# ScalarE makes the second half of a tile's weighted corners in a deformable-convolution pipeline on one Trainium2 core

## The chip, the cores and the metric

The kernel runs on one core of a Trainium2 chip. Times are device microseconds (us) of one launch. Each run of a kernel is one time; the number that counts is the median of several. The kernel before has a median of 26,714.42 us over 3 runs (26,697.99 to 26,716.61).

## The reference, cut to what matters

The program is four layers over a float32 image batch: a deformable 3x3 convolution (8 images of 64x64 pixels, 256 channels), a vector-quantisation step with 1024 codes, a linear attention, and an attention over one scalar feature per pixel. The change lies in the first layer:

```python
# per pixel, 8 groups of 32 channels, 9 points in each group: 72 points
def corner(xi, yi, wgt):
    idx = clip(yi) * Wp + clip(xi)
    return take(xg, idx) * (wgt * valid)
samp = corner(x0, y0, (1-wx)*(1-wy)) + corner(x0+1, y0, wx*(1-wy)) \
     + corner(x0, y0+1, (1-wx)*wy)   + corner(x0+1, y0+1, wx*wy)
out  = sum over the 9 points of samp * softmax(mask)     # per group
x1   = x + out @ w_out + b_out
```

So each pixel needs 72 gathered quads (4 corners x 32 channels), each corner times its own scalar weight, and then a sum over 9 points x 4 corners for each of the 256 channels.

## The kernel before, in words

**Tiles and buffers.** An image has 32 tiles of 128 pixels (one pixel to a partition); 8 images make 256 tiles. For each image a table lies in memory with, at every position, the quad of its four corners. For each tile, `offsets_in` (L619, SyncE) loads `win`: 72 table indices and 288 corner weights per pixel. GpSimd (`pair`, L644) then issues 72 indirect DMAs for the tile, one for each point (L652), each of which gathers a 128-float quad for each of the 128 pixels into `gath[:, slot, k, :]`. There are two slots, used by even and odd tiles.

**The sum of a tile** is cut into steps that `schedule` (L277) places between other work, in the same order on every engine. `sum_a` waits until the 72 gathers have landed and multiplies the first 36 quads in place by their weights (`products`, L1445, one VectorE instruction at L1449). `sum_b` reduces them to 128 channels (`added`, L1453, one reduction at L1456), and multiplies the other 36. `sum_c` reduces those and raises `samp_ready`. Then TensorE transposes the result, ScalarE copies it (L862), TensorE applies the output weights and VectorE's `tail` (L1473) adds the residual.

**Who waits for whom.** GpSimd starts the gathers of tile n when `win` of its slot has been loaded (L648) and when the sum of tile n-2, which used the same slot of `gath`, is done (`samp_ready`, L649). `win` of a slot is reloaded as soon as both products of the tile have been made (L620). So one tile is being gathered while the one before is being summed.

**What stands beside the tiles.** While image b is sampled, the same engines do the later layers of image b-1 and prepare the table and offsets of image b+1. Over the 32 tiles the other work goes through stages: quantisation (tiles 0 to 7, `vq_*`), maxima of the keys (8 to 11, `kmax_*`), the linear attention (12 to 19, `qkv_*`, with table entries), its output (20, 21), preparation (22, 23), the last attention with the offsets of the next image (24 to 31, `att_*` and `ln_*`). A tile has four places, q = 0 to 3, where a piece of the sum goes: `sum_a`, `sum_b`, `sum_c`, `tail`. Image 0 has no later layers beside it, image 7 no next image, and after tile 255 the later layers of image 7 run alone.

In the last attention, for instance, every engine has for each q: `att_a` (ScalarE makes four exponentials of 1024 columns, L800, VectorE multiplies and sums each, L1254), a piece of the offsets (`ln_a`, `ln_b`, `ln_d`, `ln_e`; `ln_a` is a convolution of 18 VectorE steps, L1327 and L1324), the piece of the sum, then `att_b` (ScalarE copies at L807 and takes an exponential at L809, and VectorE gates with it at L1269 to L1276). An engine runs its list strictly in order. Only at L862 (`sum_c`) did ScalarE have a part in the sum.

Of the kernel before, what the change touches and what calls it, by code (L numbers as in the profile page):

```python
# [21 lines left out]
ACT = mybir.ActivationFunctionType  # L22
# [10 lines left out]
GC = C // G  # L33
GK = G * K2
# [69 lines left out]
HK = GK // 2  # L104
# [5 lines left out]
def build(nc, t, out):  # L110
    ctx = ExitStack()

    def sb(name, shape, dt=F32):
        return ctx.enter_context(nc.sbuf_tensor(name, shape, dt))
# [4 lines left out]
    def sem(name):  # L119
        return ctx.enter_context(nc.semaphore(name))  # L120

    def at(k, n=P):
        return bass.ds(k, n)

    with ctx:
# [51 lines left out]
        gath = sb("gath", [P, 2, GK, QUAD])  # L177
        img0 = gath[:, :, :, :].rearrange("p s k q -> p (s k q)")[:, 0:CH * N].rearrange("p (h n) -> p h n", h=CH)
        win = sb("win", [P, 2, NW])
        wts = win[:, :, GK:NW].rearrange("p s (k a) -> p s k a", a=4)  # L180
# [56 lines left out]
        def scores_of(q):  # L237
# [8 lines left out]

        CREDITS = {
            "sync": {},
            "vector": {"f_stat": 1, "tab_evac": 2, "c_own": 4, "samp_ready": 2, "x1_ready": 1, "big_free": 1, "vq_sc": 2,
                       "vq_diag": 2, "km_red": 1, "q_sub": 1, "q_acc": 1, "o_upd": 1, "l_red": 1, "a_ttr": 2,  # L250
                       "a_out": 1, "xp_rel": 2, "tab_free": 2, "x1_free": 1, "off_stored": 1, "out_free": 1},
            "scalar": {"f_applied": 1, "q_ev": 1, "q_T": 1, "l_ev": 1},
# [2 lines left out]
        names = """held in_parts e2st setup_dve setup_pe setup_act  # L255
            f_loadA f_loadB f_stat f_applied conv_own cvT ln_own ln_var ln_root ln_scale ln_done lnT gelu proj
            w_y w_done offst off_stored staged tab_mm tab_evac tab0 tab1 tab_free
            of0 of1 lm mexp w_own gath00 gath01 gath10 gath11 c_own samp_ready sampT sT_ready so
            x1_ready x1st xr_ld x1_free st1_done
            emb_ld big_free xp0 xp1 xp_rel xst st_done  # L260
            vq_gt vq_sq vq_mm vq_x2 vq_sc vq_own vq_diag vq_bc vq_hot vq_q vq_upd
# [5 lines left out]
        S = {n: sem(n) for n in names}  # L267
        block = ctx.enter_context(nc.Block())

        def hold(eng):  # L270

            eng.sem_inc(S["held"], 1)
# [250 lines left out]
        def _(sp):  # L523
# [93 lines left out]
                sp.sem_inc(S["off_stored"], 1)  # L617

            def offsets_in(n, slot, half):  # L619
                sp.wait_ge(S["c_own"], n * 2 + 2)  # L620
                hold(sp)
                sp.dma_start(win[:, slot, :], samp_d[at(n, 1), :, :].rearrange("o p n -> p (o n)"))\
                    .then_inc(S[f"of{slot}"], 16)
# [6 lines left out]
            def tail(n, b, tile):  # L630
# [5 lines left out]
            schedule(sp, dict(setup=setup, post_start=post_start, first_chunk=first_chunk, chunk_in=chunk_in,  # L636
                              chunk_out=chunk_out, att_b=att_b, f_stats_in=f_stats_in, f_apply=f_apply,
                              table_b=table_b, ln_e=ln_e, offsets_in=offsets_in, tile_loads=tile_loads,
                              tail=tail), period=2)

# [42 lines left out]
        def _(act):  # L683
# [171 lines left out]
            def ln_e(fi, s, first=False):  # L855
                c = fi * CHUNKS + s
                act.wait_ge(S["lm"], c + 1)
                act.activation(lb, lb, ACT.Exp).then_inc(S["mexp"], 1)

            def sum_c(n, slot):  # L860
                act.wait_ge(S["sampT"], n + 1)
                act.activation(sT[:, :, :], psS[:, 0, :, :], ACT.Copy).then_inc(S["sT_ready"], 1)  # L862
# [1 line left out]
            schedule(act, dict(setup=setup, norm=norm, vq_a=vq_a, kmax_a=kmax_a, kmax_end=kmax_end, qkv_a=qkv_a,  # L864
                               qkv_b=qkv_b, qkv_c=qkv_c, pre_a=pre_a, att_a=att_a, att_b=att_b, f_apply=f_apply,
                               first_apply=first_apply,
                               table_a=table_a, ln_b=ln_b, ln_c=ln_c, ln_d=ln_d, ln_e=ln_e,
                               sum_c=sum_c))


# [204 lines left out]
        def _(dve):  # L1075
# [369 lines left out]
            def products(n, slot, j):  # L1445

                k = slice(j * HK, (j + 1) * HK)
                quads = gath[:, slot, k, :].rearrange("p k (a c) -> p (k a) c", c=GC)
                dve.tensor_tensor(quads, quads,  # L1449
                                  wts[:, slot, k, :].rearrange("p k a -> p (k a)").unsqueeze(2)  # L1450
                                  .broadcast_to([P, HK * 4, GC]), ALU.mult).then_inc(S["c_own"], 1)

            def added(n, slot, j):  # L1453

                dve.wait_ge(S["c_own"], n * 2 + j + 5)
                return dve.tensor_reduce(  # L1456
                    samp[:, j * P:(j + 1) * P].rearrange("p (g c) -> p g c", g=G // 2),
                    gath[:, slot, j * HK:(j + 1) * HK, :].rearrange("p (g k) (a c) -> p g c (k a)", g=G // 2, c=GC),
                    AX.X, ALU.add)

            def sum_a(n, slot, half, part, turn):
                dve.wait_ge(S[f"of{slot}"], (half + 1) * 16)
                dve.wait_ge(S[f"gath{part}{slot}"], (turn + 1) * (GK * 16))
                products(n, slot, 0)

            def sum_b(n, slot):
                added(n, slot, 0)
                products(n, slot, 1)

            def sum_c(n, slot):  # L1470
                added(n, slot, 1).then_inc(S["samp_ready"], 1)

            def tail(n, b, tile):  # L1473
# [3 lines left out]
                for h in range(CH):  # L1477
# [7 lines left out]
                               qkv_b=qkv_b, qkv_c=qkv_c, ctx_end=ctx_end, out_b=out_b, pre_b=pre_b, pre_end=pre_end,  # L1485
                               att_a=att_a, att_b=att_b, post_end=post_end, first_stats=first_stats, f_stats=f_stats, table_b=table_b,
                               ln_a=ln_a, ln_b=ln_b, ln_c=ln_c, ln_e=ln_e, sum_a=sum_a, sum_b=sum_b,
                               sum_c=sum_c, tail=tail))

# [37 lines left out]
```

## Time and profile before

| | |
|---|---|
| median of 3 runs | 26,714.42 us |
| the profiled execution: its time | 26,731.34 us |
| its span, first to last instruction | 26,729.5 us |
| GpSimd (POOL) busy | 19,744.2 us, 74% |
| VectorE (DVE) busy | 13,116.9 us, 49% |
| TensorE (PE) busy | 8,251.8 us, 31% |
| ScalarE (ACT) busy | 3,739.6 us, 14% |
| DMA engines | 72 GB/s on average, 16.3% of their time for the gathers' queue, 7.8% for SyncE's |

The profile is one execution. A page of it has the busy time of each engine, the chain of work that ended last (followed back from the last instruction through what released each step), and the costliest groups of instructions with their mean duration and the idle time in front of them. The trace behind the page can be asked for a stretch of time, instruction by instruction, or for the waits of one engine.

### The profile page before, as it was taken

To read this page: it belongs to the slowest core of one execution; us is meant where nothing else is said; L and a number is where in the kernel's file an instruction comes from. 1 tells how busy PE (TensorE), PEld (TensorE's weight loads), DVE (VectorE), ACT (ScalarE), POOL (GpSimd) and SP (SyncE) were. 2 spreads that over 40 slices of the span, in tenths; PEclk is the share of its full clock that TensorE was granted. 3 is DMA by queue.
4 is the path that set the end of the run, shared out by engine and by line. 5 is a ranking of instruction groups with operands and counts; after the bars stand their busy time and mean duration, and the time that the engine had idled before them with its cause. 6 is when DMAs were issued, how large, how long until landed. Compare 5 with 4: busy or idle time off the path is not lost.

```text
span 26729.5 us, 136638 instructions
## 1 busy us (share of the span) xinstructions
PE 8251.8 (31%) x30664; PEld 5800.4 (22%) x30664; DVE 13116.9 (49%) x14606; ACT 3739.6 (14%) x7541; POOL 19744.2 (74%) x18436
## 2 busy tenths in 40 slices
PE   2001132431424223341333314243142422323055
PEld 2001121321313112221222212132131311211033
DVE  4323553357534664346643475345753466433454
ACT  1000000113000220003100130011300022000214
POOL 5777777777777777777777777777777777777720
PEclk6555566665656556665666656666565655655576
DMA  2222222222222222222222222222222222222211
GB/s 78 60 67 75 58 73 72 74 88 72 69 74 80 79 75 72 73 85 71 76 73 71 87 69 74 72 75 87 72 69 74 80 79 72 65 60 73 61 43 36
DMA packets 1064967, 1912.49 MB, mean 72 GB/s; under 512 B 328689, under 2 KB 567537, under 8 KB 1064562
## 3 DMA queue, kind: packets, MB, share of 16 engines
q0 software_dynamic: 589824, 1209.14, 16.3%
q1 hardware_dynamic: 474738, 699.17, 7.8%
q14 instruction: 300, 2.46, 0.0%
q8 instruction: 105, 1.72, 0.0%
HBM read 1582.98 MB, written 324.01 MB: 71 GB/s over the span
## 4 chain that ended last, share of the span: by engine, by line
POOL 73%; issue 22%; PE 2%; DVE 1%; ACT 0%; DMA 0%; POOLq 0%; SPq 0%; ACTq 0%; DVEq 0%
POOL gath L652 73%; PE psP L874 1%; PE psF L874 1%; PE psM L874 0%; ACT wx L800 0%; DVE i L1134 0%; DVE big L1127 0%; DVE m L1131 0%; ACT R L695 0%; PE psO L874 0%; DVE wx L1254 0%; DVE samp L1456 0%; POOLq L649 0%; ACT R L762 0%; PE psO L977 0%
## 5 line engine op out<-in xcount | busy, mean ns | idle before, releaser
L652 POOL DMA_INDIRECT gath<-table,win x18432 | 19744.0, 1071 | 5833.5 <-issue 5833.5
L1449 DVE TENSOR_TENSOR gath<-gath,win 128x4608 f32<-128x4608 f32 x512 | 2536.7, 4954 | 8840.0 <-DMA gath<-table,win 8840.0
L1456 DVE TENSOR_REDUCE samp<-gath 128x128 f32<-128x4608 f32 x512 | 4064.6, 7939 | 3.2
L800 ACT ACTIVATE wx<-big,nb,x1c 128x1024 f32<-128x1024 f32 x1024 | 1259.6, 1231 | 2499.4 <-DVE dn L1254 2474.4
L1254 DVE CUSTOM_DVE_ANT_0 wx<-wx,big 128x1024 f32<-128x1024 f32 x1024 | 1244.8, 1224 | 428.6 <-ACT wx L800 380.2
L874 PE MATMUL psF<-w_in,stg 128*128 128x256 f32 x4352 | 1253.9, 455 | 264.3 <-ACT stg L832 243.1
L1060 PE MATMUL psS<-cst,samp 128*128 128x128 f32 x512 | 144.6, 376 | 3675.0 <-DVE samp L1456 3674.6
L874 PE MATMUL psP<-wx,R 128*128 128x256 f32 x3072 | 1172.0, 538 | 154.3 <-ACT R L695 138.9
L874 PE MATMUL psM<-big 128*128 128x128 f32 x8192 | 1161.5, 310 | 168.6 <-DVE big L1146 168.6
L874 PEld LDWEIGHTS psM<-big 128*128 128x128 f32 x8192 | 1136.6, 224 | 257.3 <-DVE big L1146 195.8
L874 PEld LDWEIGHTS psF<-w_in,stg 128*128 128x128 f32 x4352 | 997.6, 234 | 510.3 <-issue 293.1
L862 ACT ACTIVATE sT<-psS 128x256 f32<-128x256 f32 x256 | 98.3, 384 | 6965.3 <-PE psS L1060 6958.0
L1013 PE MATMUL psP<-cst,R 128*128 128x128 f32 x512 | 218.5, 428 | 2734.3 <-DVE R L1276 2690.8
L874 PE MATMUL psO<-R,cst 128*128 128x128 f32 x512 | 166.6, 419 | 2782.9 <-DVE R L1139 2782.9
L977 PE MATMUL psO<-cst,R 128*128 128x128 f32 x512 | 145.7, 379 | 2412.7 <-DVE R L1198 2412.7
L1060 PEld LDWEIGHTS psS<-cst,samp 128*128 128x128 f32 x512 | 65.6, 175 | 3768.8 <-issue 3206.3
L874 PE MATMUL psP<-R,wx 128*128 128x512 f32 x512 | 361.5, 871 | 1689.4 <-DVE km L1164 1394.9
L695 ACT ACTIVATE R<-xp,nrmP 128x128 f32<-128x128 f32 (+1 forms) x1792 | 859.8, 529 | 80.5 <-PE psP L874 36.0
L874 PEld LDWEIGHTS psP<-wx,R 128*128 128x128 f32 x3072 | 767.4, 267 | 426.0 <-ACT R L695 156.6
L1304 DVE SCALAR_TENSOR_TENSOR R<-bin_bc,cst,psF 128x256 f32<-128x256 f32 x952 | 410.5, 477 | 822.0 <-PE psF L874 821.9
L718 ACT ACTIVATE x2c<-psO 128x1 f32<-128x1 f32 x256 | 43.9, 171 | 4990.7 <-PE psP L874 3613.2
L874 PEld LDWEIGHTS psO<-R,cst 128*128 128x128 f32 x512 | 103.5, 252 | 2874.9 <-DVE R L1139 2874.9
(172 smaller groups left out, 14092.6 us busy)
## 6 DMA issues: line engine op xcount, KB each, us to landing
gath<-table,win POOLq DMA_INDIRECT x18432
xp<-x SPq DMA_DIRECT2D x384, 512.0 KB, 4.2
table<-R SPq DMA_DIRECT2D x238, 512.0 KB, 2.9
x<-xp SPq DMA_DIRECT2D x128, 512.0 KB, 2.9
R<-in_xT SPq DMA_DIRECT2D x112, 512.0 KB, 5.3
sampling<-wout SPq DMA_DIRECT2D x64, 720.0 KB, 3.6
win<-sampling SPq DMA_DIRECT2D x256, 180.0 KB, 2.4
xr<-in_xT SPq DMA_DIRECT2D x256, 128.0 KB
```

The source lines that it names most:

```text
L652: pool.indirect_dma_start(gath[:, slot, k, :], None, table[:, :], bass.IndirectOffsetOnAxis(ap=win[:, slot, k:k + 1].bitcast(U32), axis=0))\
L695: last = act.activation(dst(h), src(h), ACT.Identity, bias=nrm[kind][:, 9, h:h + 1], scale=nrm[kind][:, 8, h:h + 1])
L800: act.activation(ex[:, j % 2, :], x02[:, 0, j * 1024:(j + 1) * 1024], ACT.Exp, bias=nb[:, 2, at(s * QT + q, 1)], scale=x1c[:, at(s * QT + ...
L862: act.activation(sT[:, :, :], psS[:, 0, :, :], ACT.Copy).then_inc(S["sT_ready"], 1)
L874: return pe.matmul(dst, lhsT, rhs, start=first, stop=last)
L977: ins = pe.transpose(psO[:, 0, h * P:(h + 1) * P], qn[:, h * P:(h + 1) * P], ident)
L1013: pe.transpose(psP[:, 0, k], gt[:, h, :], ident)
L1060: ins = pe.transpose(psS[:, 0, h, :], samp[:, h * P:(h + 1) * P], ident)
L1254: dve.tensor_tensor_reduce(ex[:, j % 2, :], ex[:, j % 2, :], x02[:, 1, j * 1024:(j + 1) * 1024], 1.0, 0.0, ALU.mult, ALU.add, dn[:, 1, j:j ...
L1304: ins = dve.scalar_tensor_tensor((tabt0 if first else tabt)[:, slot, :, a, :], bin_bc[:, :].rearrange("p (g c) -> p g c", g=G), valid[:, a ...
L1449: dve.tensor_tensor(quads, quads, wts[:, slot, k, :].rearrange("p k a -> p (k a)").unsqueeze(2) .broadcast_to([P, HK * 4, GC]), ALU.mult). ...
L1456: return dve.tensor_reduce(samp[:, j * P:(j + 1) * P].rearrange("p (g c) -> p g c", g=G // 2), gath[:, slot, j * HK:(j + 1) * HK, :].rearr ...
```

## The change

The first half of a tile's products stays one VectorE instruction. The second half (36 quads, 4 corners each) is made by ScalarE: 144 activations of 128x32, each a copy scaled by one weight column, in a new step `sum_a` of ScalarE at the same place of the order. It waits for the tile's `win` and gathers as VectorE does, and its last activation raises a new semaphore `c_act`. VectorE's second reduction waits for that, its first one for its own products. `win` is reloaded when the tile's sum is done (`samp_ready`), no longer when the products are.

```diff
-            "vector": {... "c_own": 4, "samp_ready": 2, ...
+            "vector": {... "c_own": 2, "samp_ready": 2, ...
 
             def offsets_in(n, slot, half):
-                sp.wait_ge(S["c_own"], n * 2 + 2)
+                sp.wait_ge(S["samp_ready"], n + 1)
 
+            def sum_a(n, slot, half, part, turn):          # ScalarE
+                act.wait_ge(S[f"of{slot}"], (half + 1) * 16)
+                act.wait_ge(S[f"gath{part}{slot}"], (turn + 1) * (GK * 16))
+                hold(act)
+                for k in range(HK, GK):
+                    for a in range(4):
+                        corner = gath[:, slot, k, a * GC:(a + 1) * GC]
+                        ins = act.activation(corner, corner, ACT.Copy, scale=wts[:, slot, k, a:a + 1])
+                ins.then_inc(S["c_act"], 1)
 
             def added(n, slot, j):                         # VectorE
-                dve.wait_ge(S["c_own"], n * 2 + j + 5)
+                if j:
+                    dve.wait_ge(S["c_act"], n + 1)
+                else:
+                    dve.wait_ge(S["c_own"], n + 3)
 
             def sum_b(n, slot):                            # VectorE
                 added(n, slot, 0)
-                products(n, slot, 1)
```

HK is 36, GK 72 and GC 32. The credits are the values that the semaphores start with.

## Rows read from the trace of the kernel before

**Rows 1.** The page's chain that ended last: shares of the span by engine.

```profile
POOL 73%; issue 22%; PE 2%; DVE 1%; ACT 0%; DMA 0%; POOLq 0%; SPq 0%; ACTq 0%; DVEq 0%
```

**Rows 2.** The page's costliest groups: busy us, mean ns | idle before, releaser.

```profile
L652 POOL DMA_INDIRECT gath<-table,win x18432 | 19744.0, 1071 | 5833.5 <-issue 5833.5
L1449 DVE TENSOR_TENSOR gath<-gath,win 128x4608 f32<-128x4608 f32 x512 | 2536.7, 4954 | 8840.0 <-DMA gath<-table,win 8840.0
L1456 DVE TENSOR_REDUCE samp<-gath 128x128 f32<-128x4608 f32 x512 | 4064.6, 7939 | 3.2
```

**Rows 3.** POOL's waits, 300 to 25,500 us: waited for, total us, times, longest us.

```profile
POOL gath L652 <- issue: 5580.0, 18310, 0.3
```

**Rows 4.** Timeline, all engines, at one tile's sum: start us, us, instruction [idle before].

```profile
1010.51 4.96 DVE L1449 TENSOR_TENSOR gath<-gath,win 128x4608 f32<-128x4608 f32 x1 [67.55 <-DMA gath<-table,win]
1011.63 4.65 POOL L652 DMA_INDIRECT gath<-table,win  x1 [0.31 <-issue]
...
1016.59 0.94 POOL L652 DMA_INDIRECT gath<-table,win  x1 [0.30 <-issue]
...
1023.27 4.95 DVE L1449 TENSOR_TENSOR gath<-gath,win 128x4608 f32<-128x4608 f32 x1
1024.08 4.95 POOL L652 DMA_INDIRECT gath<-table,win  x1 [0.30 <-issue]
```

**Rows 5.** ACT's groups by shape: busy us, mean ns | idle before.

```profile
L695 ACT ACTIVATE R<-xp,nrmP 128x128 f32<-128x128 f32 x1536 | 666.7, 483 | 13.7 <-issue 5.7 <-DVE nrmP L1113 5.1 <-DMA xp<-x 1.9
L695 ACT ACTIVATE R<-xp,nrmP 128x512 f32<-128x512 f32 x256 | 193.1, 804 | 66.7 <-PE psP L874 36.0 <-DMA xp<-x 24.9 <-DVE nrmP L1113 5.7
...
L851 ACT ACTIVATE R<-psF,cols 128x512 f32<-128x512 f32 x126 | 91.2, 773 | 12.0 <-PE psF L1043 11.4
...
L786 ACT ACTIVATE big<-psP,b 128x512 f32<-128x512 f32 x64 | 44.0, 687 | 1196.0 <-PE psM L874 1196.0
```

**Rows 6.** Timeline of ACT in the last attention of image 1's stretch.

```profile
6161.65 0.88 ACT L695 ACTIVATE R<-xp,nrmP 128x128 f32<-128x128 f32 x2
...
6210.86 0.36 ACT L807 ACTIVATE R<-psP 128x256 f32<-128x256 f32 x1
```

**Rows 7.** Timeline of DVE over the same tile, from its products to the next tile's.

```profile
6132.57 4.96 DVE L1449 TENSOR_TENSOR gath<-gath,win 128x4608 f32<-128x4608 f32 x1 [14.94 <-DMA gath<-table,win]
6137.45 0.15 DVE L1269 TENSOR_SCALAR gate<-gex 128x1 f32<-128x1 f32 x1
...
6169.50 7.98 DVE L1456 TENSOR_REDUCE samp<-gath 128x128 f32<-128x4608 f32 x1
...
6213.91 10.69 DVE L1324 SCALAR_TENSOR_TENSOR R<-pad,dwk,R 128x512 f32<-128x512 f32 x16
6235.74 4.97 DVE L1449 TENSOR_TENSOR gath<-gath,win 128x4608 f32<-128x4608 f32 x1 [11.14 <-DMA gath<-table,win]
```

**Rows 8.** DVE's waits in 5,925 to 6,542 us (last attention).

```profile
DVE gath L1449 <- DMA gath<-table,win: 82.2, 6, 15.0
```

**Rows 9.** DVE's waits in 4,645 to 5,331 us (linear attention).

```profile
DVE gath L1449 <- DMA gath<-table,win: 212.0, 7, 53.9
```

**Rows 10.** Timeline in the linear attention: a tile's products on DVE, and ACT behind them.

```profile
4744.64 4.96 DVE L1449 TENSOR_TENSOR gath<-gath,win 128x4608 f32<-128x4608 f32 x1 [25.32 <-DMA gath<-table,win]
```

**Rows 11.** ACT's timeline there.

```profile
4751.57 0.38 ACT L773 ACTIVATE big<-psO 128x256 f32 x1 [31.03 <-PE psO L977]
```

**Rows 12.** Timeline of DVE at the change of image: last tile of image 1, first of image 2.

```profile
6544.19 4.96 DVE L1449 TENSOR_TENSOR gath<-gath,win 128x4608 f32<-128x4608 f32 x1 [15.09 <-DMA gath<-table,win]
...
6650.59 4.95 DVE L1449 TENSOR_TENSOR gath<-gath,win 128x4608 f32<-128x4608 f32 x1
...
6682.96 8.04 DVE L1456 TENSOR_REDUCE samp<-gath 128x128 f32<-128x4608 f32 x1
```

**Rows 13.** The page's DMA issues: count, KB each, median us to landing.

```profile
win<-sampling SPq DMA_DIRECT2D x256, 180.0 KB, 2.4
```

**Rows 14.** Timeline of DVE at the last tile of all.

```profile
25579.73 4.96 DVE L1449 TENSOR_TENSOR gath<-gath,win 128x4608 f32<-128x4608 f32 x1 [45.70 <-DMA gath<-table,win]
```

More of the change, by code:

```diff
@@ L248, in build @@
             "sync": {},
-            "vector": {"f_stat": 1, "tab_evac": 2, "c_own": 4, "samp_ready": 2, "x1_ready": 1, "big_free": 1, "vq_sc": 2,
+            "vector": {"f_stat": 1, "tab_evac": 2, "c_own": 2, "samp_ready": 2, "x1_ready": 1, "big_free": 1, "vq_sc": 2,
                        "vq_diag": 2, "km_red": 1, "q_sub": 1, "q_acc": 1, "o_upd": 1, "l_red": 1, "a_ttr": 2,
@@ L257, in build @@
             w_y w_done offst off_stored staged tab_mm tab_evac tab0 tab1 tab_free
-            of0 of1 lm mexp w_own gath00 gath01 gath10 gath11 c_own samp_ready sampT sT_ready so
+            of0 of1 lm mexp w_own gath00 gath01 gath10 gath11 c_own c_act samp_ready sampT sT_ready so
             x1_ready x1st xr_ld x1_free st1_done
@@ L866, in _ @@
                                first_apply=first_apply,
-                               table_a=table_a, ln_b=ln_b, ln_c=ln_c, ln_d=ln_d, ln_e=ln_e,
+                               table_a=table_a, ln_b=ln_b, ln_c=ln_c, ln_d=ln_d, ln_e=ln_e, sum_a=sum_a,
                                sum_c=sum_c))
```

## The prediction

> **What bounds the kernel now.** I read the chain that ended last first. 73% of the span is GpSimd's gathers and 22% the "issue" between them [rows 1], so GpSimd sets the time. The groups by cost give the size: 18,432 gathers of 1071 ns on average, with 5833.5 us of idle time between them, none of it put down to another engine [rows 2]. The view of GpSimd's waits shows that between 300 and 25,500 us no gap was longer than 0.3 us [rows 3]: GpSimd never waited for a free slot or for its indices. So work that the change adds or takes on VectorE or ScalarE counts only if it makes GpSimd's instructions shorter or makes GpSimd wait. VectorE waited 8840.0 us for gathers over the 256 tiles, 34.5 us a tile [rows 2]. That is the room in the other engines' loop, unequal by stage.
>
> Then I asked why the mean of a gather is 1071 ns. The timeline at one tile's sum [rows 4] shows it. A gather takes 0.94 us, and the next starts 0.30 us later. But the gather that starts at 1011.63, while VectorE's product (1010.51 to 1015.47) runs, takes 4.65 us and ends at 1016.28, 0.81 us behind the product. The gather at 1024.08 takes 4.95 us and ends at 1029.03, again 0.81 us behind its product (1023.27 to 1028.22). Between them, over the 7.9 us reduction, gathers take 0.94 us, like the one at 1016.59. So each product holds up one gather: 4.65 - 0.94 = 3.7 us for a tile's first product, 4.95 - 0.94 = 4.0 us for its second. The whole excess is 19,744 - 18,432 x 0.94 = 2418 us [rows 2, 4]; the 512 products at 3.7 and 4.0 make 1971 us of that.
>
> The Trainium skill, page "SBUF — State Buffer" (its section on the separate sides of SBUF), says that VectorE and GpSimd share a port pair which one of them locks for a whole instruction, and lists for VectorE operations in a 2-port mode or, against a GpSimd operation that reads SBUF, with two SBUF inputs. The warning box beneath names only the 2-port mode for descriptors that cannot be written. If the box were the whole rule, this float32 tensor_tensor would hold nothing and the change would save nothing; the rows, in which two-input products hold the gathers and one-input reductions do not, go with the list. The same page says that ScalarE never waits on anyone at its port.
>
> **What the change takes away.** One of two products per tile, the second, at 4.0 us of GpSimd each: 256 x 4.0 = 1024 us. The bounds: as little as the first product's 3.7 us (947 us), as much as all excess shared over the 512 products, 2418 / 512 = 4.7 us (1209 us). I take 4.0, because its row is that very instruction. The first product stays and goes on holding its gather. A GpSimd tile, 97.7 us in quiet stages (72 x 1.25 + 7.7), becomes 93.7.
>
> **What it adds: 144 activations of 128x32 on ScalarE.** The trace has none of this size with one pointer operand. The nearest row is L695, 128x128 with a scale and a bias column: 483 ns alone, and two in a row take 0.88 us, so the second starts 0.39 to 0.40 us after the first [rows 5, 6]. From 128 to 512 columns the same line goes from 483 to 804 ns, 0.84 ns a column [rows 5]; 96 columns fewer are 0.08 us. A second column operand costs 773 - 687 = 0.09 us (L851 has scale and bias, L786 a bias only; both 512 columns from PSUM) [rows 5]. That gives 0.39 - 0.08 - 0.09 = 0.22 us each, 144 x 0.22 = 31.5 us a tile, 8,100 us in all on an engine now busy for 3740. Upper bound 0.39 us each, the row unshortened: 56 us a tile. Lower bound 0.13 us, if the other column operand went as well: 19 us.
>
> The Trainium skill, "ScalarE: Activation LUTs", rules for kernel authors, says that multiplications belong on VectorE and not on ScalarE. By work it is right here: about 31 us of ScalarE replace 4.95 us of VectorE. Followed blindly it would forecast a slower kernel, which is so only where ScalarE's 31 us reach GpSimd.
>
> **Does it reach GpSimd? The fullest stage.** In the last attention of images 1 to 6, a tile lasts 103.2 us (6132.57 to 6235.74) and VectorE waits for the gathers 82.2 / 6 = 13.7 us of it [rows 7, 8]: its own loop is 89.5 us. Now `att_b` of q = 0 followed the product at +4.9 us (L1269) [rows 7]. It needs ScalarE's exponential, which comes behind the 31.5 us: L1269 moves to about +32. ScalarE also had two exponentials of the next `att_a` ready and now hasn't; I put 1.3 us more for that, an estimate. So all that follows, the first reduction too, comes 28.5 us later (31.5, + 0.6 for the copy [rows 6] and a one-column exponential, + 1.3, - 4.9); the second product (4.9 us) is gone behind it. The loop is 89.5 + 28.5 - 4.9 = 113 us, against GpSimd's 103.2 - 4.0 = 99.2. It looks too long, but it shortens itself. ScalarE is through with `att_a` at 6210.8 (L807 starts at 6210.86 [rows 6]), while VectorE convolves until 6224.6 [rows 7]. Once the tiles run late against their gathers, ScalarE begins its products up to 13.8 us before VectorE reaches its own. So the lag grows for one or two tiles to some 14 us and stops: 113 - 13.8 = 99.3 us, equal to GpSimd's 99.2.
>
> A lag costs nothing while GpSimd's slot is free in time. Now the sum of a tile is done 6177.5 - 6132.6 = 44.9 us after its product starts [rows 7]. With a lag of 14 us it is 14 + 44.9 + 28.5 - 4.9 - 13.8 = 69 us after the gathers landed, plus the moved load of `win`, 2.4 us to landing [rows 13] and about 1 us on SyncE's queue, 73 us. GpSimd wants the slot 99 us after: 26 us are left. The load behind `samp_ready` blocks nothing on SyncE that was due earlier: what follows it in that queue is the output of the next `att_b`, which comes later than the sum.
>
> At a change of image the loop is 106.4 us (6544.19 to 6650.59) with VectorE not waiting at all [rows 12]; with 23.6 added and 13.8 off it is 116 against GpSimd's 94 to 99, and the lag rises to about 33 us. The slot is still free in time: 33 + 40.4 (from 6650.59 to the sum's end at 6691.0 [rows 12]) + 7 (ScalarE's scores now wait for the 31.5 us, where the second product ended at 25.7) + 3.4 = 84 against 94. I take stalls of 0 and keep 0 to 40 us an image for the range.
>
> **The other stages.** In the linear attention VectorE waits 212.0 us in 7 tiles, 53.9 in one of them, so 26.3 in the others; its loop is 98 - 26.3 = 71.7 us [rows 9]. ScalarE's first step behind `sum_a` is L773, at 4751.57, 6.9 us after the product's start [rows 10, 11]; it moves to +31.5, which delays the table entry and the first reduction by 24.6. 71.7 + 24.6 - 4.9 = 91.4 against 94: it fits by 2.6 us. With 13.7 and 26.3 in these two, the other stages must have more than the mean of 34.5 us [rows 2], and their loops are the shorter for it.
>
> **The end.** Behind the last gather (product at 25579.73 [rows 14], span to 26,729.5) all is serial, and the last tile has the attention beside it: +28.5 - 4.9 = 24 us, between -5 and 50.
>
> Sum, on the profiled execution's own 26,731.3: - 1024 + 24 = 25,731. The median of the runs lies 17 us under it: 25,714, or 3.7% less than before.
>
> **The rivals.**
> A. Activations do not overlap or shorten as I reckon, and ScalarE becomes the bound: slower than before. In the attention the loop exceeds GpSimd's tile by (A - 31.5) us, A being ScalarE's time for the 144; in the linear attention by (A - 34). For 8 tiles of each in 6 images, less the slack (26 us once, and about 20), the stall is roughly 16 A - 560 us per image. It eats the 1024 - 24 us gained at A = 45, 0.315 us an activation; beyond that it is slower. At the bound of 0.39 (A = 56) it is 6 x 336 = 2000 us: 27,730 us. For it: 0.39 is the nearest row as it stands. Against: a shorter instruction was never longer in the rows. 5%.
> B. The same, mildly: 0.25 to 0.30 us each, or fetching the longer program, or worse transitions; 6 stalls of 30 to 100 us: 25,900 to 26,400. 12%.
> C. The gathers are held by something other than the product, such as the moment at which a slot turns over, and the held gather merely moves: 26,714 + 24 = 26,738, no change. Against it, both held gathers end 0.81 us behind a product. 3%.
> D. More is saved than one row says (the 4.7 us): 25,530. 3%.
> The forecast has 77%, its own range 25,640 to 25,830.
>
> Within 0.2% (53 us) is what a measurement of this kernel can tell from no change. Faster: forecast, B, D and a part of A below the break-even: 93%. Same 3%, slower 4%. The range of 8 in 10 takes in the bounds of the held gather and some stalls: 25,620 to 25,930.
>
> **What would show it.** Gathers still x18432, mean 1071 - 1024/18.432 = about 1015 ns; L1449 x256; one gather of 4.6 us a tile and none near 4.95 in the quiet stages; 144 activations in 31 us with a start every 0.22 us; no gap above 0.3 us on GpSimd; VectorE's wait for gathers near zero in the last attention and a few us in the linear one; L1456's second reduction waiting for ScalarE in image 0. It would be wrong if GpSimd shows waits for VectorE's sums (A, B), or if a gather of 4.9 us stands where the second product was (C).

## The result, and the profile after

The changed kernel takes 25,742.49 us (median of 4 runs, 25,741.38 to 25,743.63) against 26,715.51 us in the same comparison, a ratio of 0.9637 with a 95% interval of 0.962 to 0.9654. It is faster by 973 us. The forecast was 25,714, so 28 us less than was measured.

The costliest groups of the changed kernel's page, columns as in [rows 2]:

```profile
L652 POOL DMA_INDIRECT gath<-table,win x18432 | 18739.0, 1017 | 5839.5 <-issue 5839.2
L867 ACT ACTIVATE gath<-gath,win 128x32 f32<-128x32 f32 x36864 | 7837.0, 306 | 4520.9 <-DMA gath<-table,win 3703.9
L1469 DVE TENSOR_REDUCE samp<-gath 128x128 f32<-128x4608 f32 x512 | 4067.1, 7943 | 1067.0 <-ACT gath L867 1065.9
L1459 DVE TENSOR_TENSOR gath<-gath,win 128x4608 f32<-128x4608 f32 x256 | 1269.3, 4958 | 4303.1 <-DMA gath<-table,win 4303.1
```

The same 18,432 gathers take 18,739.0 us where they took 19,744.0 [rows 2]: 1005 us less, 3.93 us for each of the 256 products taken away. That is the whole gain and a little more (973 us by the medians, 990 by the two profiled executions). ScalarE's 36,864 activations fill 7837 us of recorded time beside it, and VectorE now waits 1066 us for them. Neither makes GpSimd late, as its waits between 300 and 24,500 us show (total us, times, longest us, the view of [rows 3]):

```profile
POOL gath L652 <- issue: 5579.9, 18310, 0.3
POOL gath L652 <- DVE samp L1469: 0.3, 1, 0.3
```

A tile of image 0, as in [rows 4]: VectorE's timeline, and the gather that GpSimd's timeline has there.

```profile
987.67 4.96 DVE L1459 TENSOR_TENSOR gath<-gath,win 128x4608 f32<-128x4608 f32 x1 [50.66 <-DMA gath<-table,win]
992.66 7.88 DVE L1469 TENSOR_REDUCE samp<-gath 128x128 f32<-128x4608 f32 x1
1018.32 7.84 DVE L1469 TENSOR_REDUCE samp<-gath 128x128 f32<-128x4608 f32 x1 [17.79 <-ACT gath L867]
```

```profile
988.76 4.69 POOL L652 DMA_INDIRECT gath<-table,win  x1 [0.30 <-issue]
```

The first product still holds a gather for 4.69 us. The second product and the gather of 4.95 us beside it are gone. The second reduction waits 17.8 us for ScalarE and ends at 1026.2, some 55 us before GpSimd wants the slot again (one GpSimd tile of 93.7 us behind 987.67). ScalarE's instructions of this tile (duration min/median/max ns, first and last start):

```profile
L867 ACT ACTIVATE gath<-gath,win x144: 304/305/322, 987.7 to 1018.0; 128x32 f32<-128x32 f32 x144
```

From the first start to the last there are 143 steps in 30.3 us, so one every 0.212 us, though each activation is recorded as 0.305 us long: they overlap.

The last attention of image 1, where the prediction saw the least room. VectorE's timeline over a tile, to be held against [rows 7], then ScalarE's, then GpSimd's:

```profile
5706.71 4.95 DVE L1459 TENSOR_TENSOR gath<-gath,win 128x4608 f32<-128x4608 f32 x1
5727.15 0.15 DVE L1279 TENSOR_SCALAR gate<-gex 128x1 f32<-128x1 f32 x1 [15.49 <-ACT gex L809]
...
5799.99 10.68 DVE L1334 SCALAR_TENSOR_TENSOR R<-pad,dwk,R 128x512 f32<-128x512 f32 x16
5810.59 4.95 DVE L1459 TENSOR_TENSOR gath<-gath,win 128x4608 f32<-128x4608 f32 x1
```

```profile
5726.66 0.36 ACT L807 ACTIVATE R<-psP 128x256 f32<-128x256 f32 x1
...
5796.95 15.36 ACT L867 ACTIVATE gath<-gath,win 128x32 f32<-128x32 f32 x72
```

```profile
5810.47 5.89 POOL L652 DMA_INDIRECT gath<-table,win  x1 [0.30 <-issue]
```

No wait stands in front of VectorE's products any more: they run late against their gathers. But ScalarE begins the next tile's products at 5796.95, 13.6 us before VectorE reaches its own at 5810.59. That is the head start that the prediction reckoned at up to 13.8. The last row shows something that it had not: a product that comes late can start just behind the start of a gather (5810.59 against 5810.47), and hold that one for its full length, 5.89 - 0.94 = 4.95 us instead of 3.7. It is no single case. In 48 tiles, as many as the 8 of the last attention in 6 images, a gather starts 0.11 to 0.13 us before the product and is held for 4.94 to 4.95 us, and in all 48 the product follows the convolution's step (L1334) without a pause. Where a gather starts at the same distance but the product comes behind another instruction or a pause (26 tiles of this trace, 30 before), that gather is not held, and the next one is. Why the step before it matters was not tried.

### The profile page after: what moved, and what is told of

The parts are those of the page before. It is cut to its first block, busy times and chain, and to the rows that moved or that the text cites. A ratio compares the mean times of both kernels' runs of the same rounds, so it can differ in the third digit from the quotient of the medians.

```text
span 25739.5 us, 173421 instructions
## 1 busy us (share of the span) xinstructions
PE 8197.4 (32%) x30664; PEld 5774.9 (22%) x30664; DVE 11894.8 (46%) x14350; ACT 11547.4 (45%) x44405; POOL 18739.2 (73%) x18436
## 4 chain that ended last, share of the span: by engine, by line
POOL 72%; issue 23%; PE 2%; DVE 1%; ACT 1%; DMA 0%; POOLq 0%; SPq 0%; ACTq 0%; DVEq 0%
POOL gath L652 72%; PE psP L884 1%; PE psF L884 1%; PE psM L884 0%; ACT wx L800 0%; DVE i L1144 0%; DVE big L1137 0%; DVE m L1141 0%; ACT gath L867 0%; ACT R L695 0%; PE psO L884 0%; DVE wx L1264 0%; DVE samp L1469 0%; POOLq L649 0%; DVE big L1156 0%
## 5 line engine op out<-in xcount | busy, mean ns | idle before, releaser
L652 POOL DMA_INDIRECT gath<-table,win x18432 | 18739.0, 1017 | 5839.5 <-issue 5839.2
L867 ACT ACTIVATE gath<-gath,win 128x32 f32<-128x32 f32 x36864 | 7837.0, 306 | 4520.9 <-DMA gath<-table,win 3703.9
L1459 DVE TENSOR_TENSOR gath<-gath,win 128x4608 f32<-128x4608 f32 x256 | 1269.3, 4958 | 4303.1 <-DMA gath<-table,win 4303.1
L773 ACT ACTIVATE big<-psO 128x256 f32 x256 | 97.0, 379 | 1781.0 <-PE psO L987 1774.0
```

The source lines that it names most:

```text
L652: pool.indirect_dma_start(gath[:, slot, k, :], None, table[:, :], bass.IndirectOffsetOnAxis(ap=win[:, slot, k:k + 1].bitcast(U32), axis=0))\
L867: ins = act.activation(corner, corner, ACT.Copy, scale=wts[:, slot, k, a:a + 1])
L1459: dve.tensor_tensor(quads, quads, wts[:, slot, k, :].rearrange("p k a -> p (k a)").unsqueeze(2) .broadcast_to([P, HK * 4, GC]), ALU.mult). ...
```

## The experiments

All ratios are against the kernel before, run beside them (26,712.41 us for the first four, 26,720.87 for the other three). Each kernel has 4 runs, that of experiment 6 has 2.

**1. The second product left out, nothing in its place.** ScalarE's part is dropped; the second half is summed unweighted.

```diff
-                               ... ln_e=ln_e, sum_a=sum_a,        # ScalarE's list of steps
+                               ... ln_e=ln_e,
...
-                if j:
-                    dve.wait_ge(S["c_act"], n + 1)
-                else:
+                if not j:
```

> The changed kernel with ScalarE's 144 activations left out and nothing in their place: the second half of the quads is summed without its weights. It tells what ScalarE's work still costs. Theory 1 (a VectorE product with two inputs from SBUF holds one gather for its length, and ScalarE's work is hidden but for the end): 22 us less behind the last gather, and in the last attention of images 1 to 6 the first product comes in time again and holds its gather for 3.7 instead of 4.9 us, 48 x 1.2 = 58 us: 25,742 - 80 = 25,660 us, between 25,640 and 25,690. GpSimd busy about 18,680 us. Rival (ScalarE's activations slow other things too, say GpSimd's instructions or VectorE's by their own SBUF traffic): 25,600 or less. Rival (they cost nothing at all): 25,740.

Measured: 25,662.44 us, ratio 0.9603 (0.9587 to 0.9619). ScalarE's work therefore costs 80 us of time in the changed kernel. 62 us of that lie in the gathers:

```profile
L652 POOL DMA_INDIRECT gath<-table,win x18432 | 18676.8, 1013 | 5837.1 <-issue 5837.1
```

18,739.0 - 18,676.8 = 62, for which late first products had been reckoned at 58. It also gives what the second products had cost the gathers before: 19,744.0 - 18,676.8 = 1067 us, 4.17 each. The rivals, by which the activations slow others or cost nothing, fall.

**2. The same products, their weights in PSUM.** Both products stay on VectorE; `psS` is idle until the tile's transpose, so its first 288 columns take the weights.

```diff
+        wps = psS[:, :, :, :].rearrange("p a h n -> p (a h n)")
...
             def products(n, slot, j):
+                if j == 0:
+                    dve.tensor_copy(wps[:, 0:4 * GK], win[:, slot, GK:GK + 4 * GK]).then_inc(S["c_w"], 1)
+                    dve.wait_ge(S["c_w"], n + 1)
...
-                dve.tensor_tensor(quads, quads, wts[:, slot, k, :]...broadcast_to([P, HK * 4, GC]), ALU.mult)
+                dve.tensor_tensor(quads, quads, wps[:, j * HK * 4:(j + 1) * HK * 4].unsqueeze(2)
+                                  .broadcast_to([P, HK * 4, GC]), ALU.mult)
```

> The kernel before, both products on VectorE, with one edit: the tile's 288 weights are first copied to PSUM (one VectorE copy of 288 columns, about 0.4 us), and the products read them there. The same multiplications at the same place, but with one input from SBUF instead of two. Theory 1 (the hold comes from the two SBUF inputs): no gather above 1 us beside a product; 512 holds of 3.7 to 4.1 us go, 26,715 - 2,014 = 24,700 us, between 24,620 and 24,800. GpSimd's mean gather about 962 ns. Rival 2 (any long VectorE pass over the quads that writes them holds the gathers, whatever it reads): 26,720 to 26,830. Rival 3 (the hold comes from reading the same slot's indices buffer as the gathers): half of it at most is left.

Measured: 24,726.57 us, ratio 0.9256 (0.924 to 0.9271), 1986 us less than before. The timeline of all engines at a tile's sum, and the page's group:

```profile
955.39 0.46 DVE L1450 COPY psS<-win 128x288 f32<-128x288 f32 x1 [59.33 <-DMA gath<-table,win]
955.89 4.95 DVE L1453 TENSOR_TENSOR gath<-gath,psS 128x4608 f32<-128x4608 f32 x1
956.52 0.94 POOL L653 DMA_INDIRECT gath<-table,win  x1 [0.30 <-issue]
957.76 0.94 POOL L653 DMA_INDIRECT gath<-table,win  x1 [0.30 <-issue]
959.01 0.94 POOL L653 DMA_INDIRECT gath<-table,win  x1 [0.30 <-issue]
```

```profile
L653 POOL DMA_INDIRECT gath<-table,win x18432 | 17735.1, 962 | 5835.4 <-issue 5835.4
```

The product is the same 4.95 us long, writes the same 4608 columns and is beside the gathers as before. Four of them now start while it runs (the three shown and one at 960.26), and each takes 0.94 to 0.95 us; in the whole trace no gather beside a product is held. So what held them is the second input from SBUF, not the length of the pass, its writes, or VectorE's being busy: rival 2 falls.

Rival 3, that the product reads `win`, the buffer with the gathers' indices, does not fall by this run alone, since the product no longer reads `win` either. The rest of the trace settles it. L1255 reads `wx` and `big`, both in SBUF, and has nothing to do with `win` or `gath`, yet it holds a gather in the same way:

```profile
5643.85 1.22 DVE L1255 CUSTOM_DVE_ANT_0 wx<-wx,big 128x1024 f32<-128x1024 f32 x1
5644.37 1.52 POOL L653 DMA_INDIRECT gath<-table,win  x1 [0.30 <-issue]
```

The gather ends at 5645.89, 0.82 us behind VectorE's instruction at 5645.07. Such short holds are most of what is left over 0.94 us a gather in this kernel (17,735 - 18,432 x 0.94 = 409 us), L1255's alone 190 us. They also account for most of the excess that the prediction did not give to the products.

**3. Both: ScalarE's half and the first product's weights in PSUM.** The edit of 2 with 144 columns, on the changed kernel.

> The changed kernel, ScalarE making the second half, with the first product's 144 weights copied to PSUM as well. Theory 1: the last hold goes, 1,016 us less at most: 24,730. But GpSimd's tile in the last attention falls to about 96 us, and the other engines' loop with ScalarE's 31 us in it was about 99.5: the lag grows by some 4 us a tile, from 14 to over 40, plus 19 at the change of image, and GpSimd waits 20 to 50 us an image: 24,850 to 25,030, so slower than the kernel before with the weights in PSUM alone. GpSimd shows waits for samp (L1469 or so) at the end of the attention stages. Rival 2 (writing passes hold): 25,740 to 25,800. Rival 4 (the loop has more room than reckoned): 24,730, equal to the other.

Measured: 24,825.59 us, ratio 0.9294 (0.9278 to 0.9309). The order came out as expected: ScalarE's help makes it 99 us slower than experiment 2. The time lies 24 us under the range that I had given, as the stall is smaller, which GpSimd's waits show:

```profile
POOL gath L653 <- issue: 5822.7, 18391, 218.2
POOL gath L653 <- DMA win<-sampling: 105.2, 41, 13.8
```

These are the first waits of note for a slot, 105 us in 41 waits, so 18 us an image where 20 to 50 were expected. Nearly all of it stands in tiles 20 and 21, behind the linear attention, and in tile 2, behind the change of image, where the longest, 13.8 us, is. They end with `win` landing, which since the change is loaded behind the sum.

**4. ScalarE's work added, nothing taken away.** The kernel before with 144 activations over the second half, scaled by a column of ones, and VectorE's second product behind them.

```diff
+                for k in range(HK, GK):
+                    for a in range(4):
+                        corner = gath[:, slot, k, a * GC:(a + 1) * GC]
+                        ins = act.activation(corner, corner, ACT.Copy, scale=ones_m[:, 0:1])
+                ins.then_inc(S["c_act"], 1)
...
             def sum_b(n, slot):
                 added(n, slot, 0)
+                dve.wait_ge(S["c_act"], n + 1)
                 products(n, slot, 1)
```

> The kernel before, both products on VectorE, and beside them 144 activations of 128x32 on ScalarE over the second half, each scaled by a column of ones, in the place where the change put them; VectorE's second product waits for them. It is the cost part of the change alone. Theory 1: 144 activations in 30.6 us, the holds stay, and the end behind the last gather grows by 27 us; in the last attention the first product comes late (4.9 instead of 3.7 us held, 58 us in all), and the loop there is about 104 us against GpSimd's 104, so no stall: 26,715 + 85 = 26,800, between 26,750 and 26,870. Rival (ScalarE's work is what shortens something): 26,700 or less. Rival (the loop has too little room): the lag grows and GpSimd waits, 27,000.

Measured: 26,849.23 us, ratio 1.0051 (1.0035 to 1.0068). It is 137 us slower, where I had said 85; between the profiled executions it is 115. GpSimd never waited for a slot. The gathers take 19,839.4 us, 95 more than before, where 58 were reckoned, and what follows the last gather takes 17 more. So the surplus lies in how long a product holds. From the timeline of all engines:

```profile
1045.10 4.96 DVE L1459 TENSOR_TENSOR gath<-gath,win 128x4608 f32<-128x4608 f32 x1 [17.80 <-ACT gath L867]
1045.45 5.42 POOL L652 DMA_INDIRECT gath<-table,win  x1 [0.30 <-issue]
```

The second product now starts behind ScalarE's last activation, 0.35 us before a gather starts, and holds it for 4.5 us. In [rows 4] it started 0.81 us before one and held it for 4.0, the first product 1.12 us before one for 3.7. In all four rows, these three and that of 5810.47, the gather ends 0.81 to 0.82 us behind the product. So the hold is what was left of the product when the gather began, less 0.13 us: 4.96 - 0.35 - 0.13 = 4.48, 4.95 - 0.81 - 0.13 = 4.01, 4.96 - 1.12 - 0.13 = 3.71, and 5.07 - 0.13 = 4.94 for the gather at 5810.47. Over the whole trace of the kernel before, the gathers that a product holds end 0.81 to 0.83 us behind it.

**5. ScalarE at 45 us a tile.** The changed kernel with 68 more activations, scaled by ones, behind the 144: the break-even of the prediction's rival A.

```diff
+                act.wait_ge(S["c_act"], n * 2 + 1)
+                for k in range(HK, HK + 17):
+                    for a in range(4):
+                        corner = gath[:, slot, k, a * GC:(a + 1) * GC]
+                        ins = act.activation(corner, corner, ACT.Copy, scale=ones_m[:, 0:1])
+                ins.then_inc(S["c_act"], 1)
```

> The changed kernel with 68 more activations of the same shape on ScalarE behind the 144 (the first 17 quads of the second half again, scaled by ones): 45 us of ScalarE a tile instead of 30.6, the point that the prediction's rival A called its break-even. By that rival's formula (16 A - 560 us of stall an image): about 26,700 us, equal to the kernel before. By the slack read in the changed kernel's trace, where the loops of both attention stages are already about as long as GpSimd's tile and grow by 14.5 us a tile: some 200 us an image, 27,000. GpSimd waits for its slot or for win in tiles 12 to 31 of images 1 to 6, not in tiles 0 to 11. Rival (there is room, the lag takes it): 25,760 to 25,850.

Measured: 27,013.69 us, ratio 1.0107 (1.009 to 1.0124): slower than the kernel before. GpSimd's waits over the whole span, and in tiles 0 to 10 of image 1 (3,345 to 4,400 us):

```profile
POOL gath L652 <- DMA win<-sampling: 1294.8, 100, 28.0
```

```profile
POOL gath L652 <- issue: 247.8, 813, 0.3
```

1294.8 / 6 = 216 us an image, and none in image 1's quantisation and key stages. The mechanism is rival A's; its formula (160 us an image) was too mild, by a quarter of what was measured. Its two parts at 45 us are 8 x 11 - 20 = 68 us for the linear attention and 8 x 13.5 - 26 = 82 for the last one (150 in all; the constant of 560 is rounded down from 570). Measured beside image 1: 90 us in tiles 15 to 21, and 124 in tiles 26 to 31 and the first three of the next image. 47 of these fall behind the change of image, for which the formula has no term.

**6. ScalarE makes all 288.** VectorE's product is dropped; ScalarE's loop runs over all 72 quads and raises `c_act` after each half.

> ScalarE makes both halves, 288 activations (61 us a tile), VectorE no product. No gather is held by a product any more (mean of a gather about 962 ns, as with the weights in PSUM). Theory 1: ScalarE's 61 us set the loop in nearly every stage of images 1 to 7: about 33 us too long in 16 tiles of the attentions, 10 in the quantisation and output stages; 600 to 700 us an image, 28,500 to 29,300 in all. Rival (what counts is only that VectorE does not hold the gathers): 24,750.

Measured: 29,333.51 us, ratio 1.0977 (1.0955 to 1.0999), 34 us above the upper end of what was expected. From the page, and GpSimd's waits:

```profile
L652 POOL DMA_INDIRECT gath<-table,win x18432 | 17623.7, 956 | 10492.4 <-issue 5876.6
L867 ACT ACTIVATE gath<-gath,win 128x32 f32<-128x32 f32 x73728 | 15642.2, 307 | 284.5 <-DMA gath<-table,win 269.2
```

```profile
POOL gath L652 <- DMA win<-sampling: 4615.8, 211, 47.7
```

The gathers themselves are the shortest of all the kernels, 956 ns, and GpSimd waits 4616 us for its slots: the bound has gone over to ScalarE's place in the loop. The rival, by which VectorE's holds alone count, falls.

**7. Each product in four pieces.** The kernel before, two inputs from SBUF.

```diff
+                for c in range(4):
+                    k = slice(j * HK + c * 9, j * HK + c * 9 + 9)
...
+                                            .broadcast_to([P, 9 * 4, GC]), ALU.mult)
```

> The kernel before with each product cut into four VectorE instructions of 1152 columns, back to back, still with two inputs from SBUF; the same elements, some 0.05 us more each. It asks whether the hold lasts for an instruction or for as long as VectorE keeps at such work. Theory 1a (a held gather goes on when the instruction in progress ends): a gather waits for 1.2 us at most, as beside L1254's instructions of 1.23 us, of which each costs the gathers 0.17 us on average; 512 products cost 0.7 to 2 us each instead of 3.9, 25,050 to 25,700. Theory 1b (VectorE's next instruction takes the port again before the gather gets on): 26,700 to 26,800, a gather still takes 4.6 to 5 us beside a product.

Measured: 25,000.61 us, ratio 0.9357 (0.9342 to 0.9373), even below the range given for theory 1a. From the timeline of all engines, and the page:

```profile
975.22 5.15 DVE L1450 TENSOR_TENSOR gath<-gath,win 128x1152 f32<-128x1152 f32 x4
976.03 1.35 POOL L652 DMA_INDIRECT gath<-table,win  x1 [0.30 <-issue]
977.69 0.96 POOL L652 DMA_INDIRECT gath<-table,win  x1 [0.30 <-issue]
978.96 0.96 POOL L652 DMA_INDIRECT gath<-table,win  x1 [0.30 <-issue]
```

```profile
L652 POOL DMA_INDIRECT gath<-table,win x18432 | 18014.2, 977 | 5834.6 <-issue 5834.6
```

The first gather beside the four pieces waits 0.4 us; the next two take 0.96, while VectorE goes on at the same work. So a gather can get in between two pieces. Those behind the first seem to be hardly held because they have fallen into step: they start 1.27 us apart (977.69, 978.96), as the pieces do. By the reckoning of experiment 4 the gather of 977.69 is held only if a piece is in progress 0.13 us later, at 977.82; there the second piece is just ending (each is 1.35 us long, the second starting at 976.49). That is an estimate from these rows.

It does not always get in. Of the 512 products, 24 hold a gather until behind their fourth piece, by 4.0 to 5.0 us (106 us in all), among them this one:

```profile
19424.37 5.14 DVE L1450 TENSOR_TENSOR gath<-gath,win 128x1152 f32<-128x1152 f32 x4
19424.39 5.94 POOL L652 DMA_INDIRECT gath<-table,win  x1 [0.30 <-issue]
```

The distance of the two starts does not decide it: where the gather starts 0.70 to 0.73 us behind the first piece, some are held for 0.48 us and others for 4.3. Theory 1a holds for most products, 1b for these 24, and what makes the difference is open. With 1720 us gained, three more instructions per product do 1.8 times what the change did, and nothing on ScalarE is needed.

## Why the prediction was right

**The bound and the size of the gain.** GpSimd's gathers set the time, and the change makes them shorter: right, by the waits of 0.3 us in both kernels. 4.0 us were taken for each removed product, 1024 in all, and 1005 were measured, 3.93 each. The difference is made of two things that the prediction did not separate. The removed products were worth 1067 us, 4.17 each, by experiment 1. And where the first product comes late, in the last attention, it holds 4.95 instead of 3.7, which by the same experiment takes back 62 us. One term was 43 us too small and another, of 62 us, was missing; that they nearly cancel is luck. The mechanism, one gather held by each product, is not luck.

**ScalarE's price.** 0.22 us an activation was forecast from the nearest row less one operand and 96 columns; 0.212 was measured. The step that mattered was to take the distance of two starts, not the duration: the recorded 0.305 us x 144 = 44 us is what experiment 5 has for a real distance, and that kernel is slower than before. The Trainium skill, "ScalarE: Activation LUTs", section "What ACT_TABLE_LOAD costs", gives 186 ns + 93 ns for one column operand + 0.833 ns a column, with 93 ns of overlap back to back. An estimate by these figures for 32 columns is 306 ns and, from start to start, 213 ns; the trace agrees on both, 305 and 212.

**The last attention.** The loop of 113 us was to shorten itself to 99.3 by a head start of 13.8 us. Measured: a head start of 13.6 us, and six tiles from the product at 5706.71 to the one at 6307.37 at 100.1 us each. This and the next two readings come from VectorE's and ScalarE's timelines:

```profile
6307.37 4.95 DVE L1459 TENSOR_TENSOR gath<-gath,win 128x4608 f32<-128x4608 f32 x1
...
6425.44 4.95 DVE L1459 TENSOR_TENSOR gath<-gath,win 128x4608 f32<-128x4608 f32 x1
```

**The change of image.** The loop was forecast at 116 us and is 6425.44 - 6307.37 = 118.1; the slot was still free in time, as GpSimd's view has no wait for it above 0.3 us.

**The linear attention.** ScalarE's first step behind `sum_a` was to move to 31.5 us after the product's start, and the table entry by 24.6 us.

```profile
4657.91 4.95 DVE L1459 TENSOR_TENSOR gath<-gath,win 128x4608 f32<-128x4608 f32 x1
...
4694.49 0.87 DVE L1314 SCALAR_TENSOR_TENSOR R<-bin_bc,cst,psF 128x256 f32<-128x256 f32 x2 [29.27 <-PE psF L884]
```

```profile
4659.12 30.59 ACT L867 ACTIVATE gath<-gath,win 128x32 f32<-128x32 f32 x144
4689.62 0.36 ACT L773 ACTIVATE big<-psO 128x256 f32 x1
```

L773 is at +31.7 where it was at +6.9 [rows 10, 11]: 24.8 us later, where 24.6 were forecast. VectorE then waits 29.27 us for the table's products. It fitted: VectorE's products still waited a few us for the gathers there (18.8 us in 5 of them between 4,500 and 5,300 us), about what was said to be left.

**The end.** 24 us were added for what lies behind the last gather; from the last product's start to the end of the span it is 25,739.5 - 24,580.71 = 1158.8 us against 1149.8 [rows 14], 9 us more. The last tile itself did what was said:

```profile
24580.71 4.96 DVE L1459 TENSOR_TENSOR gath<-gath,win 128x4608 f32<-128x4608 f32 x1 [18.25 <-DMA gath<-table,win]
24611.72 0.15 DVE L1279 TENSOR_SCALAR gate<-gex 128x1 f32<-128x1 f32 x1 [26.05 <-ACT gex L809]
```

The gate waits 26 us for ScalarE. SyncE's load of the attention's weights (L582), which begins the image after, is issued 75.8 us behind the last product's start in the changed kernel and 53.4 before, so 22.4 us were lost there:

```profile
24656.54 1.53 SPq L582 DMA_DIRECT2D wx<-in_w_qkv  x1
```

```profile
25633.10 1.44 SPq L582 DMA_DIRECT2D wx<-in_w_qkv  x1
```

The later layers of image 7, which the change does not touch, then took 13 us less (1083.0 against 1096.4). 10 of the 13 us lie in one stretch, some 505 us behind that load. The columns are the stretch, its length, the busy time of TensorE's matmuls, of its weight loads, of VectorE, ScalarE and GpSimd, the granted TensorE clock, the DMA engines' share and GB/s, before and after:

```profile
26140.00:26232.00 92.00, 79.06 (x206) 54.08 (x204) 18.60 (x48) 17.83 (x49) 0.00 (x0) 0.50 0.04 11
25160.50:25242.50 82.00, 68.65 (x205) 47.40 (x203) 18.32 (x48) 17.84 (x49) 0.00 (x0) 0.60 0.04 13
```

The same matmuls but one ran at the lower of TensorE's two clock levels (a granted clock of 0.50, 1.2 GHz) for all of the 92 us before, and with a mean of 0.60 after. The change touches none of this work, and no run shows why the clock rose earlier. These 10 us are chance, and with them the end that was measured says little about the 24 that were forecast; in experiment 4, with the same work on ScalarE, it is 17 us longer than before. Another 6 us were lost ahead of the first gather, which the prediction did not foresee. In the seven experiments GpSimd's first wait lies between 217.9 and 221.1 us, with and without ScalarE's products, against 216.6 before and 222.7 after: it differs from execution to execution, and no run ties it to the change. The sum of the profiled executions closes: - 1005 + 6 + 9 = - 990, from 26,729.5 to 25,739.5, against - 1024 + 24 = - 1000. The medians differ by 973, because the profiled execution before lay 16 us above its median and that of the changed kernel 1 us below.

**Where the prediction was weak.** Its argument that the product's second input from SBUF is what holds rested on products against reductions; the two also differ in what they write. Experiment 2 has made it firm. The break-even of rival A was off: at 45 us of ScalarE the kernel is not equal but 293 us slower. The formula takes off 46 us of slack, and even without any it gives 8 x 13.5 + 8 x 11 = 196 us an image where 216 were measured; what it lacks most is the change of image. And the change, though forecast well, is the dearer remedy: of the two kernels that leave the work on VectorE, one gains 1986 us and one 1720.

## What to carry to other kernels

When an engine that issues indirect DMAs sets the time, look at its longest instructions one by one and at what ran beside them; a mean of 1071 ns hid durations of 0.94 and 4.95 us. If a two-input VectorE instruction stands beside each long one, first move an input to PSUM or cut the instruction in pieces: moving the work to another engine also removes the hold, but needs room in that engine's loop, and 14 us too many a tile turned a gain of 973 us into a loss of 293. For short instructions back to back, count the distance between starts, not the duration.

## What the runs showed of the hardware that was not expected

- A VectorE tensor_tensor with both inputs in SBUF (128x4608, 4.95 us) holds an indirect DMA's instruction on GpSimd until 0.81 us behind its own end; with one input in PSUM the same instruction holds none (0.94 us each). Shorter ones with both inputs in SBUF hold as well (1.22 us on other buffers: 1.52 us for a gather). The page "SBUF — State Buffer" of the Trainium skill says in its list that a VectorE operation with two SBUF inputs takes the shared port pair against a GpSimd operation that reads SBUF, and the trace agrees if the indirect DMA's instruction counts as one: its indices lie in SBUF, in `win`.
- Four pieces of 1152 columns in place of one instruction of 4608 mostly let the gather in between (0.4 us where 3.7 had been), but in 24 of 512 products it was held through all four.
- The hold depends on the phase of the two: 3.7, 4.0 or 4.5 us for the same product, as it starts 1.12, 0.81 or 0.35 us before the gather. It was 4.95 us where the product started 0.12 us behind the gather's start and directly behind the convolution's step, and nothing at that distance elsewhere.
